# Who splits the keys of the first attention, and three moves in VectorE's order

## The chip, the cores and the metric

The kernel runs on one core of a Trainium2 chip. The metric is the device time of one execution in microseconds (us), as the median over runs. A profiled execution gives a trace beside it: for every instruction its engine, start and duration, and what ended the idle time before it. The engines are TensorE (PE; its weight loads are PEld), VectorE (DVE), ScalarE (ACT), GpSimd (POOL) and SyncE (SP, which here only issues DMAs).

## The reference

Two blocks of attention and mixture of experts, on 8 batches of 256 tokens of width 128. Cut to its outline:

```python
x: (8, 256, 128) float32;  ctx: (8, 256, 128) float32

def _layernorm(x): (x - mean) / sqrt(var + 1e-5)          # over the last axis

def _L0_xattn_ref(q, k, v, Wq, Wk, Wv, bv, Wo, bo):       # first attention: 16 heads of 8
    qh, kh = q @ Wq.T, k @ Wk.T                           # k = v = ctx
    vh = v @ Wv.T + bv
    scores = qh @ kh.T / sqrt(8)
    mask = jnp.triu(ones((Sq, Sq)), k=0).at[0, 0].set(False)
    probs = softmax(where(mask, -inf, scores))
    return (probs @ vh) @ Wo.T + bo

def _L0_ffn_ref(x, ...):  # rmsnorm, causal rotary attention (16 heads of 4, latent width 64),
    ...                   # then 8 experts of width 256, the 2 best of each token
def _L1_xattn_ref(...):   # second cross attention: rotary, 16 heads of 8, no mask
def _L1_ffn_ref(...):     # 8 experts of width 512, queues of bounded capacity
    ...
x = x + _L0_xattn_ref(_layernorm(x), ctx, ctx, ...)
x = x + _L0_ffn_ref(_layernorm(x), ...)
x = x + _L1_xattn_ref(_layernorm(x), ctx, ctx, ...)
x = x + _L1_ffn_ref(_layernorm(x), ...)
```

## The kernel before

The program is written engine by engine. Each engine has its own instruction list, and semaphores are the only order between engines. It runs three attention stages, called `a0` (first attention), `f0` (the causal attention in the first expert layer) and `a1` (second cross attention), with an expert stage after `f0` and after `a1`.

**Steps.** An attention stage walks the 8 batches in a software pipeline (`run_batches`). The step of batch b works on five batches at once: `d` = b-1 (outputs: divide by the softmax sum, project, add to X), `b` (transposed scores, exponentials, masks, values), `m` = b+1 (row maxima of the scores), `f` = b+2 (queries: transpose, project, split) and `g` = b+3 (layer norm statistics, and in `a0` the projected keys). Steps run from b = -3 to b = 8, so that the first steps have no `m`, `b` or `d`, and those from b = 5 on have no `g`. `d` and `g` are both there in the steps b = 1 to 4 only. In `a0` and `a1` all steps are unrolled; in `f0` steps 1 to 4 are a hardware loop, whose semaphore values come from registers.

**Banks.** All matrix products that go through a general PSUM bank take one of the three banks `W0` to `W2` in the fixed order of `seq` in class `Layer`. PE waits (`claim`) until the engine named there has emptied what lay in the bank before. In `a0` a full step has 22 entries: xT, Q0, m, qk, o1, S0, S1, S2, Q1, o2, S3, S4, S5, o3, v, S6 to S9, kk, S10, S11. So Q0 of a step takes the bank that kk (the keys of batch g, `project_keys`, L1617) had in the step before, S2 takes the bank of o1, and Q1 that of S0.

**Keys.** A float32 product is made from bfloat16 matmuls by splitting each operand into three bfloat16 parts (high, middle, low). The keys' three parts are written to DRAM (`k_parts`) and fetched back in another layout (`KS`), by SP in `stack_keys` (L476 stores, L482 fetches; ahead of the first of them it copies selection rows between the buffers of `KS`, L580, once the rows are set by `pick_maxima`, L1511). ACT makes the high part (`high_keys`, L897, at the end of its step); it may not do so before the six stores of the batch before have landed (`k_out`). In `a0` DVE then forms the remainder from the same PSUM bank (`keys`, L1116, the last thing in its step), and POOL the middle and low part at the start of the next step (L628, L630). In `a1`, which rotates its keys, POOL forms the remainder itself (L624).

**VectorE's order in a step** (`step` in `attention_dve`): `empty_q(m, 0)` (L1172), `empty_m(b)` (L1208, L1209), in `f0` and `a1` `rotate(f)`, `statistics(g)` (L1077 to L1083), `norm_out(d)` (L1214, L1219), the row maxima (L1189) with `empty_q(m, 1)`, `add_out(d)` and `normalise(g)` between them, `minus_max(m)`, `keys(g)`. In `a0`'s step b = -2 the constant setup follows `keys(g)`: `pick_maxima`, then `split_biases` (L1523 to L1529), which waits for the small constants' DMAs.

**The other engines around it.** PE starts a step with `turn_x(f)` (L1573), `turn_parts(Q, 0)` (L1652), `turn_m(b)`, `project_qk(f)`, `scores(b, 0)` and `(b, 1)` (L1705, L1707), `turn_out(d)` (L1740, fills o1), then S0, S1 and S2 of `row_scores` (L1674, L1677), Q1, `scores(b, 2)`, `turn_norm(d)`, `scores(b, 3)`, `values(b, 0)` (L1728). POOL's step is `split_keys(f)`, `deviations(g)` (L602; in `f0` five operations, L602 to L612; it needs DVE's `statistics(g)`), the masks 0 and 1 (L690 and L692 in `a0`, L695 in `f0`), and so on; `values(b, 0)` needs masks 0 and 1.

Of the kernel before, what the change touches and what calls it, by code (L numbers as in the profile page):

```python
# [21 lines left out]
ALU = mybir.AluOpType  # L22
ACT = mybir.ActivationFunctionType
# [3 lines left out]
B, S, D = 8, 256, 128  # L27
# [10 lines left out]
MROW = 96  # L38
SLOTS = 3
K_TERMS = (0, 1, 2, 0, 1, 0)  # L40
K_SPLITS = {"a0": 2, "a1": 4}
STORES = 2
CAPACITY = 640
QT = CAPACITY // P
# [8 lines left out]
class Layer:  # L53


    def __init__(self, name, hd, causal, rope, ctx):
        self.name, self.hd, self.causal, self.rope, self.ctx = name, hd, causal, rope, ctx
        self.scale = float(hd) ** -0.5
        self.width = H * hd
        self.stack = TERMS * hd  # L60
        self.per_group = MROW // self.stack
        self.groups = H // self.per_group

        self.maxima = []
        for h8 in (0, H // 2):
            if causal:
                self.maxima += [(h, 4, 0, P) for h in range(h8, h8 + H // 2, 4)]
                self.maxima += [(h, 2, 1, S) for h in range(h8, h8 + H // 2, 2)]
            else:
                self.maxima += [(h, 2, i, S) for i in range(TPB) for h in range(h8, h8 + H // 2, 2)]  # L70
        half = len(self.maxima) // 2
        self.late = rope and ctx

        self.quad = self.groups // 2
        self.stacked = ctx
        turned = not ctx
        seq = [("xT", "f", "act"), ("Q0", "w", "dve")] + ([] if ctx else [("cT", "f", "act")])
        seq += [("m", "b", "dve")] + ([("K0", "w", "act")] if turned else [])  # L80
        seq += [("qk", "f", "dve" if rope else "act"), ("o1", "d", "dve")]
        seq += [(f"S{n}", "w", "dve") for n in range(half // 2)]
        seq += [("Q1", "w", "dve")] + ([("K1", "w", "dve")] if turned else []) + [("o2", "d", "act")]
        seq += [(f"S{n}", "w", "dve") for n in range(half // 2, half)]
        seq += [("o3", "d", "dve"), ("v", "w", "act")]
        cut = half + half * 2 // 3
        seq += [(f"S{n}", "w", "dve") for n in range(half, cut)] + ([] if turned else [("kk", "k", "dve")])
        seq += [(f"S{n}", "w", "dve") for n in range(cut, 2 * half)]
        self.seq = seq
        self.bank = {n: t % NW for t, (n, _, _) in enumerate(seq)}  # L90
        self.part = {n: p for n, p, _ in seq}
        self.who = {n: e for n, _, e in seq}

        self.cols = 384 if causal else 512
# [144 lines left out]
def program(nc, x, ctx_in, w_square, biases, g1, g2, w_down, w_qk, w_v, w_up, router, w1, w2, w3,  # L239
            gate_w, c_fc, c_proj, consts, rope_tables, turns, bias_columns, head_masks, token_rows, block_out, k_parts, out):  # L240

    with ExitStack() as stack:
# [73 lines left out]
        k_part = sb("k_part", [P, PARTS, S], BF16)  # L316
        q_s, k_s, k_t, k_rest = [T.rearrange("p i w -> p (i w)") for T in (qk_s[:, 0], qk_s[:, 1], qk_t[:, 1], rest[:, 1])]
# [81 lines left out]
        k_high, k_split, k_out = [sem(n) for n in ("k_high", "k_split", "k_out")]  # L399
# [5 lines left out]
        for L in LAYERS:  # L405
            names = [
                "ln", "rstd", "xn",
                "w_ready", "w_act", "w_dve",
                "f_ready", "f_act",
                "d_ready", "d_act", "d_dve",  # L410
                "b_ready", "b_dve",
                "high", "split",
                "max",
                "st", "exp", "pv",
                "ot", "norm"]

            names += ["k_ready", "k_dve"] if L.ctx else ["u"]

            names += ["f_dve", "rope", "qk"] if L.rope else []
            A[L.name] = {n: sem(f"{L.name}_{n}") for n in names}  # L420
# [36 lines left out]
        def earlier(L):  # L457
            return 0 if L.name == "a0" else B

        def k_at(L, f, k):  # L460
            return (2 * B if L.rope else 0) + K_SPLITS[L.name] * f.idx + k

        def stack_keys(sp, L, f):

# [125 lines left out]
        def attention_pool(pool, L):  # L590
# [28 lines left out]
            def split_keys(f):  # L619

                n = K_SPLITS[L.name]
                pool.wait_ge(k_high, earlier(L) + f.idx + 1)
                if L.rope:
                    pool.tensor_tensor(k_rest, k_s, k_part[:, 0], ALU.subtract).then_inc(k_split, 1)  # L624
                    pool.wait_ge(k_split, k_at(L, f, 2))
                else:
                    pool.wait_ge(s["k_dve"], f.of(1, 1))
                pool.tensor_copy(k_part[:, 1], k_rest).then_inc(k_split, 1)  # L628
                pool.wait_ge(k_split, k_at(L, f, n - 1))
                pool.tensor_tensor(k_part[:, 2], k_rest, k_part[:, 1], ALU.subtract).then_inc(k_split, 1)  # L630
# [207 lines left out]
        def attention_act(act, L):  # L838
# [49 lines left out]
            def high_keys(f):  # L888

                if L.rope:  # L890
                    act.wait_ge(k_split, k_at(L, f, 1))
                    src = k_s
                else:
                    src = item(f, "kk")[:, 0:S]
                if earlier(L) + f.idx:
                    act.wait_ge(k_out, 16 * STORES * PARTS * (earlier(L) + f.idx))
                act.activation(k_part[:, 0], src, ACT.Copy).then_inc(k_high, 1)  # L897

            def empty_v(m):

# [158 lines left out]
        def attention_dve(dve, L, order):  # L1059
# [42 lines left out]
            def keys(f):  # L1102

                bank = item(f, "kk")
                if L.rope:
                    if not f.first():
                        dve.wait_ge(k_split, k_at(L, f, 0))
                    for half_of, (to, col) in enumerate(((k_s, 0), (k_t, 1))):
                        last = dve.scalar_tensor_tensor(to, bank[:, half_of * S:(half_of + 1) * S], bias_cols[:, col:col + 1],
                                                        turn_t[:, half_of, :], ALU.add, ALU.mult)  # L1110
                    last.then_inc(s["k_dve"], 1)
                    return
                if not f.first():
                    dve.wait_ge(k_split, k_at(L, f, 0))
                dve.wait_ge(k_high, earlier(L) + f.idx + 1)
                dve.tensor_tensor(k_rest, bank[:, 0:S], k_part[:, 0], ALU.subtract).then_inc(s["k_dve"], 1)  # L1116

            def rotate_queries(f):

# [91 lines left out]
            def norm_out(d):  # L1211

                v = item(d, "o1")[:].rearrange("p (n g u c) -> p n g u c", g=4, u=2, c=16)
                dve.reciprocal(r_den[:], v[:, :, :, :, 8]).then_inc(s["norm"], 1)  # L1214
                dve.wait_ge(s["norm"], d.of(1, 1))
                dst = o_tok[:].rearrange("p i w -> p (i w)")[:, 0:TPB * w].rearrange(
                    "p (n u g d) -> p n g u d", u=2, g=4, d=hd)
                for u in range(2):
                    last = dve.tensor_tensor(dst[:, :, :, u, :], v[:, :, :, u, 0:hd],  # L1219
                                             bcast(r_den[:, :, :, u], 3, hd), ALU.mult)  # L1220
                last.then_inc(s["d_dve"], 1)
# [8 lines left out]
            def step(at):  # L1230
                m, f, d, g = at.m, at.f, at.d, at.g
                half = len(L.maxima) // 2
                if m:
                    empty_q(m, 0)
                if at.b:
                    empty_m(at.b)
                if f and L.rope:
                    rotate(f)
                if g and not L.late:
                    statistics(g)  # L1240
                if d:
                    norm_out(d)
                if m:
                    maxima(m, 0, half // 2)
                    empty_q(m, 1)
                    if not L.stacked:
                        empty_k(m)
                if g and L.late:
                    statistics(g)
                if m:  # L1250
                    maxima(m, half // 2, half)
                if d:
                    add_out(d)
                if m:
                    maxima(m, half, half + half // 2)
                if g:
                    normalise(g)
                if m:
                    maxima(m, half + half // 2, half + half * 2 // 3)
                if g and L.late:  # L1260
                    keys(g)
                if m:
                    maxima(m, half + half * 2 // 3, 2 * half)
                    minus_max(m)
                if g and L.stacked and not L.late:
                    keys(g)
                if L.name == "a0" and f and f.first():

                    pick_maxima(dve)
                    dve.wait_ge(loaded["small"], 16 * N_SMALL)  # L1270
                    split_biases(dve)
# [810 lines left out]
```

## Time and profile before

| | |
|---|---|
| median of 3 runs | 904.08 us (903.55 to 904.76) |
| the profiled execution | 898.16 us, its span 896.3 us |
| mean granted TensorE clock | 0.878 |
| busy share of the span | PE 72%, DVE 57%, POOL 43%, ACT 38% |
| longest entries of the chain that ended last | DVE row_max L1189 7%, PE OT L1728 7%, PE W L1674 6% |

The profile gives, per engine, the time in which an instruction ran. No engine is busy all the time, so the order of waits between them sets the time. In a row of the timeline the columns are start, duration, engine, line and operation, what is written and read with shapes, the count of merged instructions, and in brackets the idle time of that engine just before, with what ended it. `a0` runs from the start to some 192 us, `f0` from there to some 370 us.

### The profile page before, as it was taken

How to read it: one execution, taken by the hardware profiler on the slowest of the kernel's cores; microseconds unless marked ns; L12 is line 12 of the kernel's file. 1: busy time of each engine (PE TensorE's matmuls, PEld its weight loads, DVE VectorE, ACT ScalarE, POOL GpSimd, SP SyncE). 2: the span in 40 equal slices, each digit the busy share in tenths (PEclk: the TensorE clock that was granted, in tenths of full speed). 3: DMA queues.
4: the chain of work that ended last, by engine and by line, in shares of the span. 5: the costliest groups of instructions: out<-in, count | busy, mean ns of one | idle time of the engine just before them, and what ended most of it. 6: DMA issues, size and time to landing. Idle time of an engine off the chain costs nothing.

```text
span 896.3 us, 16440 instructions
## 1 busy us (share of the span) xinstructions
PE 642.2 (72%) x5505; PEld 432.1 (48%) x5506; DVE 512.1 (57%) x1336; ACT 343.3 (38%) x608; POOL 388.5 (43%) x598
## 2 busy tenths in 40 slices
PE   2478889855888898554787833789999856199970
PEld 1356666524666666342444412455555535166640
DVE  2777776615877886465333343788887745601113
ACT  1145545432466655312433310255545541043320
POOL 3244555334445543424777723233222001467771
PEclk9999999975799999855999975699999985589995
DMA  6523324700000000010111235323333001021115
GB/s 197 101 54 73 66 57 113 265 1 1 1 2 2 0 1 1 1 47 19 49 49 45 49 101 140 65 52 60 63 54 56 8 1 48 21 48 42 46 44 153
DMA packets 45952, 49.19 MB, mean 55 GB/s; under 512 B 7956, under 2 KB 38500, under 8 KB 44286
## 3 DMA queue, kind: packets, MB, share of 16 engines
q1 hardware_dynamic: 40766, 38.86, 17.9%
q0 software_dynamic: 5120, 9.46, 4.0%
q8 instruction: 41, 0.67, 0.3%
q14 instruction: 25, 0.20, 0.1%
HBM read 34.39 MB, written 14.42 MB: 54 GB/s over the span
## 4 chain that ended last, share of the span: by engine, by line
PE 47%; DVE 23%; issue 10%; DMA 7%; POOL 6%; ACT 4%; SPq 3%; POOLq 0%; DVEq 0%; ACTq 0%
DVE row_max L1189 7%; PE OT L1728 7%; PE W L1674 6%; PE ST L1957 3%; PE ST L1913 3%; PE ST L1705 3%; ACT PT L927 3%; PE W L1652 2%; PE W L1677 2%; PE OT L1968 2%; PE W L1968 2%; DMA PT<-token_rows,in_from 1%; POOL PT L690 1%; PE W L1617 1%; DVE QS L1172 1%
## 5 line engine op out<-in xcount | busy, mean ns | idle before, releaser
L1189 DVE TENSOR_REDUCE row_max<-W 128x4 f32<-128x512 f32 (+1 forms) x320 | 205.5, 684 | 67.5 <-PE W L1677 47.4
L1674 PE MATMUL W<-KS,QS 96*128 96x256 bf16 (+1 forms) x768 | 136.2, 270 | 33.1 <-DVE QS L1172 8.5
L927 ACT ACTIVATE PT<-ST,exp_shift 128x768 f32<-128x768 f32 x128 | 110.1, 899 | 49.8 <-PE ST L1707 49.8
L1674 PEld LDWEIGHTS W<-KS,QS 96*128 96x128 bf16 x768 | 72.9, 102 | 75.2 <-issue 19.3
L1728 PE MATMUL OT<-PT,VA 128*32 128x256 f32 (+1 forms) x1536 | 89.1, 349 | 11.2 <-POOL PT L695 5.8
L1705 PE MATMUL ST<-QS,KS 128*128 128x256 bf16 x384 | 82.4, 275 | 9.1 <-DVE QS L1208 7.2
L1677 PE MATMUL W<-const_b 128*128 128x128 bf16 x512 | 86.1, 229 | 0.0
L927 ACT ACTIVATE PT<-ST 128x1024 f32<-128x1024 f32 x64 | 62.8, 1022 | 34.9 <-PE ST L1709 34.7
L1728 PEld LDWEIGHTS OT<-PT,VA 128*32 128x32 f32 x1536 | 40.2, 109 | 47.4 <-issue 10.9
L690 POOL TENSOR_SCALAR_AFFINE_SELECT PT<-PT 128x508 f32<-128x508 f32 x64 | 41.2, 645 | 46.2 <-ACT PT L927 46.1
L695 POOL TENSOR_SCALAR_AFFINE_SELECT PT<-PT 128x512 f32<-128x512 f32 x64 | 40.5, 640 | 42.1 <-ACT PT L927 41.0
L1677 PEld LDWEIGHTS W<-const_b 128*128 128x128 bf16 x512 | 52.6, 103 | 0.8
L771 POOL DMA_INDIRECT PT<-token_rows,in_from x40 | 39.1, 977 | 22.6 <-DVE out_to L1326 11.2
L1652 PE MATMUL W<-const_b,parts 128*96 128x128 bf16 x384 | 36.5, 237 | 16.8 <-DVE rest L1116 11.3
L778 POOL DMA_INDIRECT block_out<-PT,out_to x40 | 40.3, 1008 | 18.3 <-issue 10.8
L1707 PE MATMUL ST<-QS,KS 128*128 128x128 bf16 x256 | 47.4, 221 | 0.0
L1705 PEld LDWEIGHTS ST<-QS,KS 128*128 128x128 bf16 x384 | 37.6, 98 | 19.5 <-DVE QS L1208 10.4
L791 POOL DMA_INDIRECT w_sb<-token_rows,from_row x40 | 38.3, 958 | 19.6 <-issue 11.3
L809 POOL DMA_INDIRECT block_out<-w_sb,to_row x40 | 39.6, 989 | 15.4 <-issue 11.3
L1913 PE MATMUL ST<-w_sb,TT 128*128 x80 | 45.4, 651 | 0.0
L849 ACT ACTIVATE xcT<-W 128x256 f32<-128x256 f32 x24 | 9.2, 384 | 92.8 <-PE W L1573 92.8
L602 POOL TENSOR_TENSOR rstd<-var_eps,half_neg 128x2 f32<-128x2 f32 x24 | 16.9, 703 | 59.2 <-DVE var_eps L1083 59.0
(236 smaller groups left out, 1277.6 us busy)
## 6 DMA issues: line engine op xcount, KB each, us to landing
KS<-k_parts SPq DMA_DIRECT2D x96, 128.0 KB, 3.6
w_sb<-block_out SPq DMA_DIRECT2D x16, 256.0 KB, 4.2
k_parts<-k_part SPq DMA_DIRECT2D x96, 32.0 KB, 1.9
ctxT<-in_ctx SPq DMA_DIRECT2D x16, 128.0 KB, 3.1
w_sb<-in_L_ffn_w SPq DMA_DIRECT2D x2, 1024.0 KB, 6.7
cf_sb<-in_L_ffn_c_fc SPq DMA_DIRECT2D x1, 2048.0 KB, 15.5
token_rows<-tokens SPq DMA_DIRECT2D x8, 256.0 KB, 2.3
block_out<-zero_row SPq DMA_DIRECT2D x1, 2048.0 KB, 9.0
```

Source lines behind the costliest of these rows:

```text
L690: pool.affine_select(diagonal[:, :, :, 1:P], diagonal[:, :, :, 1:P], [[0, 2], [0, TPB], [1, P - 1]], ALU.is_gt, 0.0, base=1, channel_multi ...
L695: last = pool.affine_select(diagonal[:, :, :, 0:P], diagonal[:, :, :, 0:P], [[0, 2], [0, TPB], [1, P]], ALU.is_ge, 0.0, base=0, channel_mu ...
L778: pool.indirect_dma_start(block_out, bass.IndirectOffsetOnAxis(ap=out_to[b.ring][:], axis=0), block_y[b.ring], None, bounds_check=CHOICES ...
L927: act.activation(PT[p % 4][:, :, 0:L.cols], ST[p % 2][:, :, 0:L.cols], ACT.Exp, bias=exp_shift[:] if L.causal else 0.0, scale=L.scale).the ...
L1189: dve.tensor_reduce(row_max[:, i, h:h + k], bank[:, 0:k * t].rearrange("p (h t) -> p h t", t=t), AX.X, ALU.max).then_inc(s["w_dve"], 1)
L1652: last = pe.transpose(bank[0:MROW, g * S + i * P:g * S + (i + 1) * P], whole(parts[m.par])[:, c:c + MROW] if L.stacked else parts[m.par][: ...
L1674: last = pe.matmul(bank[:, j * t:(j + 1) * t], QS[m.par][0:MROW, h // L.per_group, i * P:(i + 1) * P], KS[L.slot(m)][0:MROW, h, 0:t], star ...
L1677: last = pe.matmul(bank[:, j * t + i * P:j * t + (i + 1) * P], ident_b, masks[:, mask_of(L, i), :], start=False, stop=True)
L1705: last = pe.matmul(bank[:, 0:S], KS[L.slot(b)][:, h, 0:P], rhs, start=True, stop=True)
L1707: last = pe.matmul(bank[:, S:S + P], KS[L.slot(b)][:, h, P:S], rhs[:, P:S], start=True, stop=True)
L1728: last = pe.matmul(OT[32 * g:32 * g + 32, (q // 2) * S + lo:(q // 2 + 1) * S], VA[b.par][:, j, h, :], PT[(h // 2) % 4][:, h % 2, src:src + ...
L1913: pe.matmul(ST[b.par][:, 0, :], block_xT[b.par], w13_sb[:, bass.ds(expert["up"], 1), :], start=True, stop=True)\
```

## The change

Four edits. In `a0` ACT, right after the high part, copies the keys' bank in float32 to `k_s` (a second activation of 128x256), and that, not DVE, now frees the bank (`k_act` takes the place of `k_dve`). POOL forms the remainder from `k_s` in SBUF, ahead of the middle and low part, so `a0` has three POOL operations for a batch of keys instead of two. DVE's `keys(g)` is gone from `a0`, so that in step b = -2 the setup comes right behind `normalise(g)`, ahead of the second batch's keys. And in `a0` and `f0` `norm_out(d)` stands ahead of `statistics(g)`; `a1` takes its statistics elsewhere and keeps its order.

```diff
--- before.py
+++ after.py
@@ -38,7 +38,7 @@
 MROW = 96
 SLOTS = 3
 K_TERMS = (0, 1, 2, 0, 1, 0)
-K_SPLITS = {"a0": 2, "a1": 4}
+K_SPLITS = {"a0": 3, "a1": 4}
 STORES = 2
 CAPACITY = 640
 QT = CAPACITY // P
@@ -84,7 +84,7 @@
         seq += [(f"S{n}", "w", "dve") for n in range(half // 2, half)]
         seq += [("o3", "d", "dve"), ("v", "w", "act")]
         cut = half + half * 2 // 3
-        seq += [(f"S{n}", "w", "dve") for n in range(half, cut)] + ([] if turned else [("kk", "k", "dve")])
+        seq += [(f"S{n}", "w", "dve") for n in range(half, cut)] + ([] if turned else [("kk", "k", "dve" if rope else "act")])
         seq += [(f"S{n}", "w", "dve") for n in range(cut, 2 * half)]
         self.seq = seq
         self.bank = {n: t % NW for t, (n, _, _) in enumerate(seq)}
@@ -414,7 +414,7 @@
                 "st", "exp", "pv",
                 "ot", "norm"]
 
-            names += ["k_ready", "k_dve"] if L.ctx else ["u"]
+            names += ["k_ready", "k_dve" if L.rope else "k_act"] if L.ctx else ["u"]
 
             names += ["f_dve", "rope", "qk"] if L.rope else []
             A[L.name] = {n: sem(f"{L.name}_{n}") for n in names}
@@ -458,7 +458,7 @@
             return 0 if L.name == "a0" else B
 
         def k_at(L, f, k):
-            return (2 * B if L.rope else 0) + K_SPLITS[L.name] * f.idx + k
+            return (3 * B if L.rope else 0) + K_SPLITS[L.name] * f.idx + k
 
         def stack_keys(sp, L, f):
 
@@ -620,11 +620,10 @@
 
                 n = K_SPLITS[L.name]
                 pool.wait_ge(k_high, earlier(L) + f.idx + 1)
-                if L.rope:
-                    pool.tensor_tensor(k_rest, k_s, k_part[:, 0], ALU.subtract).then_inc(k_split, 1)
-                    pool.wait_ge(k_split, k_at(L, f, 2))
-                else:
-                    pool.wait_ge(s["k_dve"], f.of(1, 1))
+                if not L.rope:
+                    pool.wait_ge(s["k_act"], f.of(1, 1))
+                pool.tensor_tensor(k_rest, k_s, k_part[:, 0], ALU.subtract).then_inc(k_split, 1)
+                pool.wait_ge(k_split, k_at(L, f, n - 2))
                 pool.tensor_copy(k_part[:, 1], k_rest).then_inc(k_split, 1)
                 pool.wait_ge(k_split, k_at(L, f, n - 1))
                 pool.tensor_tensor(k_part[:, 2], k_rest, k_part[:, 1], ALU.subtract).then_inc(k_split, 1)
@@ -895,6 +894,10 @@
                 if earlier(L) + f.idx:
                     act.wait_ge(k_out, 16 * STORES * PARTS * (earlier(L) + f.idx))
                 act.activation(k_part[:, 0], src, ACT.Copy).then_inc(k_high, 1)
+                if not L.rope:
+                    if not f.first():
+                        act.wait_ge(k_split, k_at(L, f, -2))
+                    act.activation(k_s, src, ACT.Copy).then_inc(s["k_act"], 1)
 
             def empty_v(m):
 
@@ -1110,10 +1113,6 @@
                                                         turn_t[:, half_of, :], ALU.add, ALU.mult)
                     last.then_inc(s["k_dve"], 1)
                     return
-                if not f.first():
-                    dve.wait_ge(k_split, k_at(L, f, 0))
-                dve.wait_ge(k_high, earlier(L) + f.idx + 1)
-                dve.tensor_tensor(k_rest, bank[:, 0:S], k_part[:, 0], ALU.subtract).then_inc(s["k_dve"], 1)
 
             def rotate_queries(f):
 
@@ -1236,10 +1235,10 @@
                     empty_m(at.b)
                 if f and L.rope:
                     rotate(f)
+                if d:
+                    norm_out(d)
                 if g and not L.late:
                     statistics(g)
-                if d:
-                    norm_out(d)
                 if m:
                     maxima(m, 0, half // 2)
                     empty_q(m, 1)
@@ -1262,8 +1261,6 @@
                 if m:
                     maxima(m, half + half * 2 // 3, 2 * half)
                     minus_max(m)
-                if g and L.stacked and not L.late:
-                    keys(g)
                 if L.name == "a0" and f and f.first():
 
                     pick_maxima(dve)
```

## Rows read from the trace of the kernel before

**Rows 1.** Instructions on the keys' parts: min/median/max ns, and who waited, in us, times.
```profile
L628 POOL CAST k_part<-rest x16: 390/396/2442, 15.2 to 685.7; 128x256 bf16<-128x256 f32 x16
...
L624 POOL TENSOR_TENSOR rest<-qk_s,k_part x8: 665/667/672, 552.2 to 685.0; 128x256 f32<-128x256 f32 x8
...
  PE W L1652: 11.3, 7
```

**Rows 2.** Timeline of DVE, first steps of `a0`.
```profile
26.45 0.42 DVE L1116 TENSOR_TENSOR rest<-W,k_part 128x256 f32<-128x256 f32 x1 [8.18 <-ACT k_part L897]
26.90 2.29 DVE L1511 COPY KS<-const_b 32x4096 bf16<-32x4096 bf16 x1
...
34.78 0.69 DVE L1172 COPY QS<-W 96x1024 bf16<-96x1024 bf16 x1
```

**Rows 3.** Timeline of ACT, first steps.
```profile
25.93 0.38 ACT L897 ACTIVATE k_part<-W 128x256 bf16<-128x256 f32 x1 [8.48 <-DMA k_parts<-k_part]
```

**Rows 4.** Timeline of PE, first steps.
```profile
26.93 1.09 PE L1652 MATMUL W<-const_b,parts 128*96 128x128 bf16 x8 [7.85 <-DVE rest L1116]
...
35.62 0.27 PE L1674 MATMUL W<-KS,QS 96*128 96x128 bf16 x1 [6.64 <-DVE QS L1172]
...
46.68 0.44 PE L1573 MATMUL W<-const_f,xn 128*128 128x128 f32 x2 [0.79 <-DVE row_max L1189]
```

**Rows 5.** Timeline of SP's DMA issues, first steps.
```profile
22.50 3.67 SPq L482 DMA_DIRECT2D KS<-k_parts  x3
29.22 1.22 SPq L580 DMA_DIRECT2D KS<-KS  x2
...
38.39 3.99 SPq L482 DMA_DIRECT2D KS<-k_parts  x3
```

**Rows 6.** DMA issues from 25.5 to 27 us: count, KB each, us to landing.
```profile
KS<-k_parts SPq DMA_DIRECT2D x1, 128.0 KB, 2.7
```

**Rows 7.** Timeline of all engines, a full step of `a0` (b = 3).
```profile
103.03 0.38 ACT L849 ACTIVATE xcT<-W 128x256 f32<-128x256 f32 x1 [1.77 <-PE W L1573]
...
103.58 0.65 PE L1652 MATMUL W<-const_b,parts 128*96 128x128 bf16 x8 [0.58 <-DVE rest L1116]
...
106.32 0.49 DVE L1077 BATCH_NORM_STATS2 stats<-X 128x6 f32<-128x128 f32 x2
...
107.44 0.36 DVE L1214 RECIPROCAL r_den<-W 128x32 f32<-128x32 f32 x1
...
107.48 0.69 POOL L602 TENSOR_TENSOR rstd<-var_eps,half_neg 128x2 f32<-128x2 f32 x1 [2.68 <-DVE var_eps L1083]
...
108.24 1.88 DVE L1189 TENSOR_REDUCE row_max<-W 128x4 f32<-128x512 f32 x3
...
109.51 0.20 POOL L692 TENSOR_SCALAR_AFFINE_SELECT PT<-PT 128x4 f32<-128x4 f32 x1
...
110.94 0.86 PE L1728 MATMUL OT<-PT,VA 128*32 128x256 f32 x16
```

**Rows 8.** Timeline of DVE, the first step of `a0` without statistics (b = 5).
```profile
144.79 0.36 DVE L1214 RECIPROCAL r_den<-W 128x32 f32<-128x32 f32 x1 [0.49 <-PE W L1740]
```

**Rows 9.** Timeline of DVE, a full step of `f0` (b = 1).
```profile
251.49 0.49 DVE L1077 BATCH_NORM_STATS2 stats<-X 128x6 f32 x2 [0.45 <-DVE qk_t L1154]
...
252.52 0.36 DVE L1214 RECIPROCAL r_den<-W 128x32 f32<-128x32 f32 x1
...
253.19 1.88 DVE L1189 TENSOR_REDUCE row_max<-W 128x4 f32<-128x512 f32 x3
```

**Rows 10.** Timeline of POOL, `f0`, steps b = 1 (first two rows) and 2.
```profile
252.75 0.70 POOL L602 TENSOR_TENSOR rstd<-var_eps,half_neg 128x2 f32<-128x2 f32 x1 [0.91 <-DVE var_eps L1083]
...
255.02 1.23 POOL L695 TENSOR_SCALAR_AFFINE_SELECT PT<-PT 128x512 f32<-128x512 f32 x2
...
274.16 1.24 POOL L695 TENSOR_SCALAR_AFFINE_SELECT PT<-PT 128x512 f32<-128x512 f32 x2
```

**Rows 11.** Timeline of PE, the same step of `f0`.
```profile
256.49 0.86 PE L1728 MATMUL OT<-PT,VA 128*32 128x256 f32 x16 [0.20 <-POOL PT L695]
```

## The prediction

> **What bounds the kernel now.** I read the chain that ended last, then the waits on the parts of the keys, and then the timelines of single steps. No engine fills the span. In `a0` the chain returns in every step to one seam: row maxima, the remainder of the keys on DVE, Q0's transposes on PE, DVE's copy of Q0. Q0 needs the bank of the keys, and PE waited 11.3 us for DVE's remainder there, 7 times [rows 1]. These are two cases. In the step b = -1 alone it waited 7.85 us [rows 4]; in a full step 0.58 us [rows 7].
>
> The first case is a chain of queues. ACT may not write the second high part until the first batch's stores have landed, and sat 8.48 us for it, to 25.93 [rows 3]. DVE, whose next instruction was the remainder, sat 8.18 us with it, from 18.27 [rows 2]. Behind that stood pick_maxima and the split of the biases, which need nothing of these keys: they ran from 26.90 to 34.75, and only then came the copy of Q0 at 34.78 [rows 2], S0 at 35.62 [rows 4]. SP, too, stood before its copy of selection rows from 26.17 to 29.22, as it needs pick_maxima [rows 5].
>
> **First steps.** With the remainder gone from DVE, pick_maxima starts when DVE is free. That was 18.27; some 0.3 later now, since GpSimd has a subtraction of 0.667 [rows 1] ahead of the reciprocal roots that `normalise` needs, and no DVE remainder of 0.42 before it. Setup takes 34.75 - 26.90 = 7.85 us [rows 2], so it ends near 26.4. It is now under ACT's wait. Q0 needs the keys' bank: high part at 25.93 as before [rows 3], one more copy (0.38, priced as the high part, same bank and width), so about 26.65 where it was 26.93 [rows 4]. Q0's transposes of 1.09 end at 27.75, DVE's copy follows (it started with no wait at 34.78, and S0 came 0.84 later), and S0 can run at 27.77 + 0.84 = 28.6. The keys allow that: the last fetch of the first batch is issued at about 25.9 and lands 2.7 later [rows 5, 6], 28.6. S0 was at 35.62 [rows 4]: **7.0 us less**. Bounds: 7.9, the whole setup, and 3.0, if not DVE but the key transfers set the next step (third rival).
>
> What is late next: the second batch's stores. SP's selection copies come at 26.2 and not 29.22, so its chain gains 3.0; its last fetch, issued some 0.4 before the end at 42.38 [rows 5], comes near 39.0 and not 42.0, and ACT's third high part and copy then end near 39.75. PE's next Q0 is due after `turn_x`, which stood at 46.68 for 0.44 [rows 4]: 46.68 + 0.44 - 7.0 = 40.1. It holds by 0.35 us, the thinnest cover in this sum.
>
> GpSimd's split of the first queries meets the moved copy. One cast took 2.442 us against a median of 0.396 [rows 1], where the row of DVE's copy lies over it [rows 2]. That costs 2.05 us once, now near 18.5, and its result is due at 26.65: nothing. Without that cover it would cost up to 2.05.
>
> **Full steps of `a0`.** In the step of rows 7, PE waited 0.58 for the remainder. ACT's second copy is done some 0.8 after the start of the high part, while ACT waits 1.77 for the next transposes: nothing, or 0.38 a step without that wait. GpSimd's subtraction, 0.667 by the row of `a1` [rows 1], lies in a wait of 2.68 for DVE's statistics [rows 7]: nothing, bounded by 7 x 0.667 = 4.7 us if that wait were gone. So Q0, its copy, `empty_m`, the first scores all come 0.58 earlier.
>
> Then the third edit takes it back. `norm_out` needs o1, which PE turns only after the scores that `empty_m` allows. In step b = 5, without statistics, DVE stood 0.49 before it [rows 8]. In the steps b = 1 to 4 the statistics fill that hole: 106.32 to 107.44, no wait [rows 7]. Put `norm_out` first, and the hole is open: DVE is free at 106.32 - 0.58 = 105.74, o1 is there at 106.23; `norm_out` takes 108.24 - 107.44 = 0.80, the statistics 1.12, and the maximum of S0 starts at 108.15, where it was 108.24. PE may run S2 earlier, but Q1 behind it waits for the bank of S0, so nothing follows from that. Each of these 4 steps gains 0.1 (bounds: 0 and 0.58). Steps b = 0 and b = 5 lack one of the two and keep 0.58 each; in b = 6 the bank before Q0 is not of keys. **0.58 x 2 + 0.1 x 4 = 1.6 us less.** The later statistics delay GpSimd's root and masks: they end 109.71 - 107.44 = 2.3 after the statistics, thus 108.15 + 2.3 = 110.4, and `values(b, 0)` needs them at 110.94 - 0.1 [rows 7]: covered by 0.4.
>
> **Full steps of `f0`.** Here the cover is missing. GpSimd waits for the statistics (0.91), then runs five operations and masks 0 and 1, which end at 256.25 [rows 10]; `values(b, 0)` starts at 256.49, with 0.20 of idle put down to that mask [rows 11]. In step b = 2 the masks end at 275.40 [rows 10], and the values start 0.05 later. So this chain is as late as PE's own in all four steps. DVE was free at 251.04 and began the statistics at 251.49 [rows 9]. With `norm_out` first (taking 253.19 - 252.52 = about 0.7 [rows 9], its start perhaps 0.2 after 251.04) the statistics start near 252.1 and end 0.6 later than before. The row maxima behind both stand where they were, as the sum on DVE is the same. PE's list has no idle behind `values(b, 0)` until the last masks of the step, so what it starts late stays late: 0.4 in the steps with 0.2 of slack (b = 1, 3), 0.6 in the others. **2.0 us more** (bounds: 0, if PE has a slack that I don't see, and 4 x 0.8 = 3.2).
>
> The sum: -7.0 - 1.6 + 2.0 = -6.6. Against the profiled span of 896.3 us (898.16 for the execution) that makes 889.7. The median of the runs, 904.08, stands 5.9 us above that execution; the stretches at stake are waits in the order of single steps, so I take the difference over as it is: 904.08 - 6.6 = **897.5 us**.
>
> **Rivals.** (1) The reorder costs nothing: all six `a0` steps keep 0.58 and `f0` loses none. -7.0 - 6 x 0.58 = -10.5: 893.6. For it: the bank of o1 comes free a microsecond earlier. Against: Q1 waits for S0, not S2. (2) Forecast's mechanism with GpSimd bare: its subtraction is exposed, 7 x 0.667 = 4.7, no gain to speak of: -6.6 + 4.7 = -1.9, 902.2. Against: 2.68 us of wait [rows 7]. The Trainium skill, GPSIMD Engine Reference, section Engine selection, speaks against this edit: two-input elementwise work belongs on VectorE, GpSimd being about twice as slow. By that rule, twice the 0.42 of DVE's row [rows 2] is an estimate of 0.85 a time, 5.9 us bare and a time of 903.4; the row of the very shape says 0.667. (3) The key transfers set the second step: the first steps gain only SP's 3.0 us, or the setup waits for the small constants, which its second part needs. -3.0 - 1.6 + 2.0 = -2.6: 901.5. For it: 0.35 us of cover. Against: 26.17 is when SP is free, and nothing of DVE holds it then. (4) Slower: late masks. If the statistics behind `norm_out` reach GpSimd a full 1.9 us later (0.8 and 1.1) in the eight steps with both and `values(b, 0)` follows in each: 8 x 1.9 = 15.2 less the 7.0 and 1.2 of the other steps, +7.0: 911. It decides from 8.2 / 8 = 1.0 us a step; I see 0.6 in four. (5) The change does not do what it says, as other waits hold the first steps: same time.
>
> **Chances.** Forecast 0.60, with its own range of 895.5 to 899.8; rival 1 0.13; rivals 2 and 3 0.17; rival 4 0.06; rival 5 0.04. The range of 8 in 10 takes half of rival 1 and most of 2 and 3: 894.5 to 902.0. Faster by over 0.2% (1.8 us, about what a measurement of this kernel can tell): 0.60 + 0.13 + 0.14 = 0.87; within 0.2%: 0.07; slower: 0.06.
>
> **What would show it.** S0 of the first maxima near 28.6; setup from about 18.5 without a wait; Q0 of step 0 near 40.1, waiting for no keys. In full `a0` steps no wait of Q0 for a remainder, but a wait of some 0.5 of `norm_out` for o1, and a period that is hardly shorter. In `f0` a wait of 0.4 to 0.6 of `values(b, 0)` for the masks. I would be wrong if S0 stood past 30, if those `f0` waits are absent, or if the small constants land after 20.9.

## The result, and the profile after

The changed kernel takes 891.86 us (median of 4 runs, 889.8 to 894.57) against 903.9 (903.55 to 904.76) beside it: a ratio of 0.9867, interval 0.9839 to 0.9895, or 12.0 us less (9.5 to 14.5). Two later comparisons of the same two kernels gave 0.9891 and 0.9885, 9.8 and 10.4 us. Forecast were 6.6 us less, 897.5, with a range of 894.5 to 902.0: the direction was right, the gain was larger than the range allowed. The profiled execution took 892.44 us, its span 890.7.

The first steps of VectorE answer to [rows 2].

```profile
18.29 2.71 DVE L1508 COPY KS<-const_b 32x4096 bf16<-32x4096 bf16 x1
...
25.60 0.87 DVE L1526 SCALAR_TENSOR_TENSOR bias_parts<-PT,const_f,TT 3x640 bf16<-3x640 bf16 x1
28.08 0.69 DVE L1171 COPY QS<-W 96x1024 bf16<-96x1024 bf16 x1 [1.61 <-PE W L1649]
```

ScalarE [rows 3], with its new copy at L900, TensorE [rows 4] and SP's issues [rows 5] in the same stretch:

```profile
26.17 0.39 ACT L896 ACTIVATE k_part<-W 128x256 bf16<-128x256 f32 x1 [8.76 <-DMA k_parts<-k_part]
26.45 0.38 ACT L900 ACTIVATE qk_s<-W 128x256 f32<-128x256 f32 x1
...
39.29 0.39 ACT L896 ACTIVATE k_part<-W 128x256 bf16<-128x256 f32 x1 [3.90 <-DMA k_parts<-k_part]
39.57 0.38 ACT L900 ACTIVATE qk_s<-W 128x256 f32<-128x256 f32 x1
```

```profile
26.88 1.09 PE L1649 MATMUL W<-const_b,parts 128*96 128x128 bf16 x8 [7.81 <-ACT qk_s L900]
...
28.92 0.26 PE L1671 MATMUL W<-KS,QS 96*128 96x128 bf16 x1
...
39.77 0.44 PE L1570 MATMUL W<-const_f,xn 128*128 128x128 f32 x2 [0.78 <-DVE row_max L1188]
40.04 0.61 PE L1649 MATMUL W<-const_b,parts 128*96 128x128 bf16 x8
```

```profile
26.45 1.22 SPq L580 DMA_DIRECT2D KS<-KS  x2
...
35.66 3.87 SPq L482 DMA_DIRECT2D KS<-k_parts  x3
```

The setup runs from 18.29 to 26.47, nearly all of it under ScalarE's wait that ends at 26.17, and S0 starts at 28.92, with no idle time before it, instead of 35.62 after 6.64. The second batch's transfers come earlier too, and ScalarE's third high part and copy are done at 39.95, just before Q0 of step 0 at 40.04.

A full step of the first attention, b = 3, to be laid beside [rows 7]: VectorE, TensorE, then GpSimd.

```profile
93.77 0.68 DVE L1188 TENSOR_REDUCE row_max<-W 128x2 f32<-128x512 f32 x1
94.49 0.30 DVE L1195 TENSOR_SCALAR m_tok<-row_max 128x32 bf16<-128x32 f32 x1
94.82 0.43 DVE L1197 TENSOR_TENSOR max_hi<-row_max,m_tok 128x32 f32<-128x32 f32 x1
...
95.43 0.69 DVE L1171 COPY QS<-W 96x1024 bf16<-96x1024 bf16 x1
...
96.50 0.95 DVE L1208 COPY QS<-W 32x1536 bf16<-32x1536 bf16 x1
97.95 0.36 DVE L1213 RECIPROCAL r_den<-W 128x32 f32<-128x32 f32 x1 [0.49 <-PE W L1737]
...
98.75 0.47 DVE L1080 BATCH_NORM_STATS2 stats<-X 128x6 f32<-128x128 f32 x2
...
99.73 1.88 DVE L1188 TENSOR_REDUCE row_max<-W 128x4 f32<-128x512 f32 x3
```

```profile
94.51 0.44 PE L1570 MATMUL W<-const_f,xn 128*128 128x128 f32 x2
94.79 0.61 PE L1649 MATMUL W<-const_b,parts 128*96 128x128 bf16 x8
```

```profile
94.09 0.66 POOL L625 TENSOR_TENSOR rest<-qk_s,k_part 128x256 f32<-128x256 f32 x1
94.82 0.40 POOL L627 CAST k_part<-rest 128x256 bf16<-128x256 f32 x1
...
99.90 0.69 POOL L602 TENSOR_TENSOR rstd<-var_eps,half_neg 128x2 f32<-128x2 f32 x1 [3.90 <-DVE var_eps L1086]
```

Q0 follows the transposes of x 0.28 us after their start. Before it was 1.02, from the row below, which stands just ahead of [rows 7], to Q0 at 103.58:

```profile
102.56 0.44 PE L1573 MATMUL W<-const_f,xn 128*128 128x128 f32 x2
```

`norm_out` waits 0.49 for o1, as forecast. The period of a full step, taken from the start of o1's transposes to the next, is 18.55 us where it was 19.00.

A full step of the causal attention, b = 1, beside [rows 9 to 11], one row each of GpSimd and TensorE:

```profile
243.72 0.70 POOL L602 TENSOR_TENSOR rstd<-var_eps,half_neg 128x2 f32<-128x2 f32 x1 [1.42 <-DVE var_eps L1086]
```

```profile
247.45 0.86 PE L1725 MATMUL OT<-PT,VA 128*32 128x256 f32 x16 [0.87 <-POOL PT L694]
```

The values now wait 0.87 for the masks instead of 0.20. The four looped steps take 19.75, 19.42, 19.67 and 19.47 us where they took 19.18, 18.91, 19.21 and 18.97, by the starts of o1's transposes again.

### The profile page after: what moved, and what is told of

It reads as the page before. It is cut to its first block, busy times and chain, and to the rows that moved or that the text cites. A ratio compares the mean times of both kernels' runs of the same rounds, so it can differ in the third digit from the quotient of the medians.

```text
span 890.7 us, 16440 instructions
## 1 busy us (share of the span) xinstructions
PE 644.6 (72%) x5505; PEld 435.2 (49%) x5506; DVE 509.9 (57%) x1328; ACT 345.6 (39%) x616; POOL 393.7 (44%) x606
## 4 chain that ended last, share of the span: by engine, by line
PE 47%; DVE 21%; issue 10%; DMA 7%; POOL 7%; ACT 4%; SPq 3%; POOLq 0%; DVEq 0%; ACTq 0%
PE OT L1725 7%; DVE row_max L1188 6%; PE W L1671 5%; PE ST L1954 3%; PE ST L1702 3%; PE ST L1910 3%; ACT PT L930 3%; POOL PT L694 2%; PE W L1674 2%; PE OT L1965 2%; PE W L1649 2%; PE W L1965 2%; POOL PT L689 1%; PE W L1614 1%; DMA PT<-token_rows,in_from 1%
## 5 line engine op out<-in xcount | busy, mean ns | idle before, releaser
L790 POOL DMA_INDIRECT w_sb<-token_rows,from_row x40 | 38.3, 957 | 19.6 <-issue 11.3
L808 POOL DMA_INDIRECT block_out<-w_sb,to_row x40 | 39.5, 988 | 16.0 <-issue 11.3
L602 POOL TENSOR_TENSOR rstd<-var_eps,half_neg 128x2 f32<-128x2 f32 x24 | 16.9, 703 | 61.1 <-DVE var_eps L1086 59.0
```

## The experiments

Each kernel was timed in turn with the kernel before on the same chip, and one execution of each was traced; e10_before is a single execution. A "first step" below is the time from S0 to the next transposes of x, and "periods" are those of the steps b = 1 to 4.

**One part at a time.** Before unchanged; before with the setup alone ahead of `keys(g)`; before with the reorder alone; the change without the reorder.

```diff
# e2_setup, on before
+                if L.name == "a0" and f and f.first():
+                    pick_maxima(dve)
+                    ...
                 if g and L.stacked and not L.late:
                     keys(g)
# e3_reorder, on before (e4_no_reorder: the reverse, on the change)
+                if d:
+                    norm_out(d)
                 if g and not L.late:
                     statistics(g)
-                if d:
-                    norm_out(d)
```

> The kernel before, unchanged, for a second trace. Theory A (the change is worth what its two attention stages show, about 7.5 us between the traces, and the rest of the 12 us between the medians lies where nothing was changed): ratio 1.00, and a span near 902 us whose first attention and causal attention end where they did (192 and 370 us), with some 5 us more behind 370. Rival (the shown trace was a lucky one in the attention stages): the extra 5 us stand ahead of 370 us.

Measured: 903.8, ratio 1.0009 (0.9993 to 1.0024), but the trace has a first step of 12.78 us, where that of the shown trace is 11.06; its span is 901.9. Of the 5.6 us by which this span is longer, 3.0 stand ahead of the last looped step of `f0` (its transposes of x start at 326.24 instead of 323.29) and 2.6 behind it, so each of the two theories has about half.

> The kernel before with the setup alone moved ahead of the second batch's keys; DVE still forms the remainder and statistics stay ahead of the division. Forecast's mechanism: S0 near 28.7 instead of 35.6, the wait of Q0 for the remainder stays 0.58 in each full step, so 6.9 us less than before and about 5 us more than the changed kernel's gain leaves out. Rival 3 of the prediction (key transfers set the next step): 3 us less. If the gain of 12 comes from the setup in ways not seen: 10 or more.

Measured: 895.83, ratio 0.9926 (0.9902 to 0.995), 6.7 us less; S0 at 29.59, first step 11.26, the periods of `a0` 19.0 as before.

> The kernel before with the division ahead of the statistics alone. Forecast's mechanism: in f0 four steps lose 0.5 each, in a0 the hole of 0.49 ahead of the division opens in four steps, less some 0.1 by overlap: 2.0 + 4 x 0.4 = 3.6 us slower. Rival 1 (the reorder costs nothing or helps): 0 or faster.

Measured: 905.46, ratio 1.0033 (1.0018 to 1.0049), 3.0 us more; periods 19.32 (0.32 more) and 19.69, 19.41, 19.67, 19.46 (0.5 more): 4 x 0.32 + 4 x 0.5 = 3.3.

> The changed kernel with statistics put back ahead of the division. Forecast's mechanism: f0 gets back 2.0 us, and the four full steps of a0 gain 0.3 to 0.4 each: 3.3 us faster than the changed kernel, some 15 less than before. Rival 1: no difference to the changed kernel.

Measured: 891.14, ratio 0.9885 (0.9857 to 0.9912); periods 18.22 in the first attention, and 19.26, 18.90, 19.17, 18.97 in the causal one. So the keys' part gives 0.78 us a step, and the reorder takes 0.33 of it back and adds 0.5 in the causal attention. The time does not show this: some 15 us less than before were expected, 10.4 were measured, no more than the change itself has in its comparisons.

**The change again, its reorder in one stage, a better place for the statistics, and a worse one for GpSimd's split.** e6 and e7 edit VectorE's step, e8 GpSimd's step on top of e4_no_reorder.

```diff
# e6_f0_old, on the change
-                if d:
+                if d and L.name == "a0":
                     norm_out(d)
                 if g and not L.late:
                     statistics(g)
+                if d and L.name != "a0":
+                    norm_out(d)
# e7_early_stats, on the change: a0 as before the reorder; f0 as follows
+                if g and L.name == "f0":
+                    statistics(g)
                 empty_m(at.b) ... rotate(f)
+                if g and L.name == "a0":
+                    statistics(g)
                 if d:
                     norm_out(d)
-                if g and not L.late:
-                    statistics(g)
# e8_late_split, on e4_no_reorder
+                if at.f and L.stacked and not L.rope:
+                    split_keys(at.f)         # behind split_copies, not first
```

> The changed kernel again, for its size on more runs and a second trace. Theory A (four terms: first maxima 7.0 earlier; 1.7 more in the first step in those executions in which the kernel before has TensorE at its low level for longer there; 2.5 in the steps of a0; 2.1 lost in f0): 9 us less than before, between 7.4 and 9.5, and a first step of some 11 us as in the trace already seen. Rival (12 us, the first comparison, is the true size): 11 us or more, with a stage shorter that none of these terms names.

Measured: 892.73, ratio 0.9891 (0.9873 to 0.991), periods as in the first trace.

> The changed kernel with statistics ahead of the division in f0 alone. Forecast's mechanism: the periods of f0's four full steps fall back from 19.4 to 19.7 to 18.9 to 19.2, 2.0 us faster than the changed kernel; a0 keeps its 18.55. Rival 1: no difference.

Measured: 892.03, ratio 0.9868 (0.9846 to 0.9889), 0.7 us under e5_after: the first two looped steps are back at 19.25 and 18.89, the last two took 20.29 and 20.36, at a granted clock of 0.92. With such a clock in two steps this trace settles nothing for the total.

> The order of before in a0, and in f0 statistics ahead of the maxima's transposed copy and of the rotation, so that GpSimd has them some 1 us earlier than in the kernel before. If GpSimd's chain of root and masks sets the start of f0's values, as forecast, the f0 steps fall below 18.9 to 19.2, by up to 0.8 each where PE then has nothing else to wait for: 3 us less than the version with statistics put back, 14 less than before. If PE's own list is as late as that chain, as the 0.2 of slack suggests, less than 1 us.

Measured: 885.04 (883.95 to 886.93), ratio 0.9793 (0.9777 to 0.9809), the fastest of all: 18.7 us less than before, where 14 were expected. Periods 18.22, and 18.30, 18.05, 18.39, 18.08; the four looped steps are 3.5 us shorter than in e4_no_reorder, and where the rest lies stays open. GpSimd and TensorE in step b = 1 of the causal attention:

```profile
240.80 0.72 POOL L640 TENSOR_TENSOR qk_s<-qk_s,qk_t 128x256 f32<-128x256 f32 x1 [4.05 <-DVE qk_t L1153]
241.48 0.70 POOL L602 TENSOR_TENSOR rstd<-var_eps,half_neg 128x2 f32<-128x2 f32 x1
```

```profile
245.21 0.86 PE L1727 MATMUL OT<-PT,VA 128*32 128x256 f32 x16
```

The root at L602 waits for nothing now, nor do the values at L1727. The chain of statistics, roots and masks was the seam of this step, and moving the statistics ahead of the copies, not behind `norm_out`, opens it.

> The version with statistics put back, and GpSimd's split of a0's keys moved behind masks 2 and 3 of the step. Theory: VectorE's two small operations of the row maxima take 0.30 and 0.43 in the changed kernel (0.18 and 0.19 before) because GpSimd's subtraction runs beside them; moved away, they take 0.18 and 0.19 again. If the growth has another cause they stay at 0.30 and 0.43. The time may suffer, as the keys' stores come some 8 us later in the step.

Measured: 902.04, ratio 0.9979 (0.9961 to 0.9998). Moved behind masks 2 and 3, GpSimd's split of the keys lets the copy of the next keys wait, and Q0 with it. The waits from 60 to 140 us (who waits for whom: us in total, times, longest) in e8:

```profile
PE W L1651 <- ACT qk_s L902: 6.2, 4, 2.3
```

The small addition on VectorE (count, then min/median/max ns, then first and last start), in the change:

```profile
L1197 DVE TENSOR_TENSOR max_hi<-row_max,m_tok x6: 192/430/434, 76.3 to 166.0; 128x32 f32<-128x32 f32 x6
```

The same addition in e8:

```profile
L1199 DVE TENSOR_TENSOR max_hi<-row_max,m_tok x6: 191/192/193, 60.8 to 160.8; 128x32 f32<-128x32 f32 x6
```

So Q0 waits 6.2 us in four steps where it waited for nothing, and the addition is back at the 0.19 us that it took in before (L1198, median 193 ns).

**TensorE's level in the first step.** e9 runs two matmuls ahead of the idle time seven times (each counts twice in the trace, x28 for x4), e10 is before once more.

```diff
# e9_busy_pe, on before, in project_qk
-                    for i in range(TPB):
+                    for i in list(range(TPB)) * (7 if L.name == "a0" and f.idx == 1 else 1):
```

> Before, with nothing of the change; only the two query-projection matmuls of the second batch, which stand just ahead of TensorE's idle time before S0, run seven times into the same bank (same result). Theory (the first step of before is long in most executions because TensorE idles 6.64 us ahead of S0 and then runs at its low level): the filler shortens that idle time, S0 stays at 35.9 (at most 0.5 later), the high level is there within 4 us of S0, the first step from S0 to the next transposes of x takes 11.0 to 11.3 us instead of 12.8, and the time is 1.5 us under before. Rival (the level has no part in it, or the filler does not change it): 12.8 us for the step and the same time as before.

Measured: 902.18, ratio 0.9987 (0.9973 to 1.0), 1.2 us less with an interval that reaches to nothing, so the trace has to carry this one: S0 at 36.40, first step 10.88 us.

> Before once more, for a third trace of it. Theory: as in the second trace, TensorE is at its low level for some 9 us after S0, the first step takes 12.8 us, and the trace shown with the kernel (3.4 us, 11.06) is the exception. Rival: 11.1 us, and the second trace was the exception.

Measured: first step 12.80, span 901.7. TensorE in e10, then e9 (duration in the second column):

```profile
35.83 0.26 PE L1674 MATMUL W<-KS,QS 96*128 96x128 bf16 x1 [6.64 <-DVE QS L1172]
35.89 0.31 PE L1677 MATMUL W<-const_b 128*128 128x128 bf16 x1
36.00 0.31 PE L1674 MATMUL W<-KS,QS 96*128 96x128 bf16 x1
...
45.39 0.22 PE L1677 MATMUL W<-const_b 128*128 128x128 bf16 x1
```

```profile
28.59 5.78 PE L1601 MATMUL W<-w_T,xcT 128*128 128x128 f32 x28
36.40 0.22 PE L1674 MATMUL W<-KS,QS 96*128 96x128 bf16 x1 [2.03 <-DVE QS L1172]
36.45 0.22 PE L1677 MATMUL W<-const_b 128*128 128x128 bf16 x1
36.51 0.22 PE L1674 MATMUL W<-KS,QS 96*128 96x128 bf16 x1
...
37.17 0.31 PE L1677 MATMUL W<-const_b 128*128 128x128 bf16 x1
...
40.68 0.22 PE L1677 MATMUL W<-const_b 128*128 128x128 bf16 x1
```

In e10 the matmuls of 128 columns start 0.107 us apart, which is the 1.2 GHz level, until 45.39; from there 0.058 apart, at 2.4 GHz. In e9, after 2.03 us of idle time instead of 6.64, S0 starts at the upper level, which it does in none of the four traces with the idle time of 6.64 (three of before, and e3_reorder). From 37.17 to some 40.5 the matmuls are at the lower level, with a granted clock of 0.64 (36 to 40 us), and still the first step is 1.9 us shorter than in e10, while S0 stands 0.6 later. In all 15 traces the length of the first step goes with the time at the lower level: 9.3 to 9.6 us behind S0 give 12.8, and 1.3 to 4.3 us give 10.7 to 11.3.

**The two open sizes again.** e11 repeats e6; e12 and e13 put the change and the change without the reorder side by side on one chip.

> The change with the reorder in the first attention alone, as e6_f0_old, whose trace had two steps at a granted clock of 0.92. Theory (the reorder costs the causal attention 2.0 us): at a granted clock of 1.00 its steps are 19.2, 18.9, 19.2, 19.0 us, and the time is 2 us under the change. Rival (the reorder costs it nothing that counts): steps of 19.7, 19.4, 19.7, 19.5 or the same time as the change.

Measured: 891.1, ratio 0.9872 (0.985 to 0.9893); at a granted clock of 1.00 the looped steps take 19.26, 18.90, 19.16, 18.96, so 2.0 us less in these four. Of the 2 us under the change that were expected in the time, the ratios (0.9872, against 0.9891 and 0.9885 for the change) give 1.2 to 1.7, which is within their intervals.

> The changed kernel once more, beside e13_no_reorder. Theory: step periods of 18.55 us in the first attention and 19.7, 19.4, 19.7, 19.5 in the causal one, 10 to 11 us under before. Rival: the same, as the kernel is the same.

Measured: 892.59, ratio 0.9885 (0.9865 to 0.9904), 10.4 us less; periods 18.55, and 19.85, 19.43, 19.67, 19.48.

> The changed kernel with the statistics ahead of norm_out again, as e4_no_reorder. Theory (the reorder costs 4 x 0.33 + 4 x 0.5 = 3.3 us): periods of 18.22 us and 19.2, 18.9, 19.2, 19.0, and a time 3.3 us under e12_after. Rival (the later work takes back what the steps lose, as the medians of e4_no_reorder and e5_after suggest): the same periods, and a time within 1 us of e12_after.

Measured: 889.77, ratio 0.9859 (0.9836 to 0.9881): 2.8 us under e12_after, near the 3.3 of the periods (18.22, and 19.26, 18.90, 19.17, 20.36, the last at a granted clock of 0.92). VectorE in the step b = 3, for the rows of the change above:

```profile
95.60 0.95 DVE L1208 COPY QS<-W 32x1536 bf16<-32x1536 bf16 x1
96.59 0.48 DVE L1080 BATCH_NORM_STATS2 stats<-X 128x6 f32<-128x128 f32 x2
...
97.70 0.36 DVE L1213 RECIPROCAL r_den<-W 128x32 f32<-128x32 f32 x1
...
98.50 1.87 DVE L1188 TENSOR_REDUCE row_max<-W 128x4 f32<-128x512 f32 x3
```

From the start of the last copy to that of the maximum it is 2.90 us here and 3.23 in the change, 0.33 more. The hole behind the copy is 0.46 longer in the change (0.50 against 0.04), and the statistics take 0.13 less ahead of the maximum (98.75 to 99.73) than ahead of `norm_out` (96.59 to 97.70).

## Why the prediction was wrong in size

**First steps, S0: held.** Forecast at 28.6, 7.0 us less. In three traces of the change it is at 28.92, 29.09 and 29.35, in three of before at 35.62, 35.95 and 35.83: 6.7 less in the mean. e2_setup, which moves the setup alone, has it too, so the place of the setup is what does it. The thin cover held by 0.09 us instead of 0.35: 39.95 against 40.04.

**The first step after S0: missing from the sum.** I read how long TensorE idled before S0 [rows 4], and took only the delay from it. Two of three traces of before, and e3_reorder, which keeps the old first steps, have a first step of 12.8 us; only the trace I had shows 11.06. In the traces with the setup moved it is 10.7 to 11.3, 10.85 to 10.96 in the change. So in three of four traces with the old first steps the idle time costs another 1.9 us, which the change gains and the one trace hid. That TensorE's lower level behind the idle time is the cause rests on the rows of the matmuls and on e9_busy_pe: busy work in that idle time, with nothing of the change, brings the 10.88. That is one trace, beside a time only 1.2 us less, and one trace of before is short without it. Here failed the step "I take the difference over as it is": the shown execution lay 5.9 us under the median, and 1.7 of that stood in this very stretch. The forecast has no term for it, and it measured 1.9 us.

**Full steps of `a0`: mis-sized.** This is the second step that failed: "Each of these 4 steps gains 0.1" was 0.58 less 0.49. It is 0.45, by 0.78 (e4_no_reorder, e13_no_reorder: 19.00 to 18.22) less 0.33. The 0.58 in brackets ahead of Q0 was too small a price: it counts from the end of the transposes before, which overlap their successor when nothing holds it. Start to start, Q0 gains 1.02 - 0.28 = 0.74. And the wait of 0.49 is there, but costs 0.33 (e13_no_reorder). With the steps around them, the shown pair of traces gains 3.1 us from the start of step b = 0 to the last of o1's transposes in `a0`, where I had 1.6; 4 x 0.35 = 1.4 of the 1.5 between them is this error.

**Full steps of `f0`: the total held.** 2.0 forecast; periods 0.57, 0.51, 0.46 and 0.50 longer, 2.0 together, and given back by e11_f0_old. The late masks are the mechanism, as forecast, and e7_early_stats confirms it from the other side. The slack that was to make it 0.4 in b = 1 and 3 and 0.6 in b = 2 and 4 did not show, so that the exact total is in part luck.

**The sum.** -6.7 - 1.9 - 3.1 + 2.0 = -9.7, against 9.8, 10.4 and 12.0 in the three comparisons. The step periods agree to 0.1 us between traces. The terms of the start do not: the stretch of the 3.1 takes 142.1, 142.1 and 143.2 us in the traces of before and 139.0, 138.5 and 139.1 in those of the change, so it is worth 3.0 to 4.7, and the granted clock differs there (from 40 to 44 us it is 0.59 in the shown trace of the change, 1.00 in e5_after). What made the first comparison 1.6 to 2.2 us better than the others was not found; its interval reaches to 9.5.

**Rivals.** The first (no cost of the reorder) came nearest to the time, 893.6, for the wrong reason: the reorder costs 3 us (e3_reorder, e13_no_reorder). The second (GpSimd bare) fell: GpSimd waits 3.90 for the statistics after its three operations, and e8_late_split shows that it does decide once the split comes late. The third, fourth and fifth fell with the rows above; half a microsecond of late masks in the four steps of `f0` is all there is.

## What to carry to other kernels

Price a wait by the distance between two starts with and without it, not by the idle time in brackets alone. Where a change takes away idle time of TensorE, look in more than one execution at how long its matmuls run afterwards, since what an idle stretch costs can lie behind it. And where a reorder opens a hole on one engine and lengthens a chain on another, look for the early end of that chain: the statistics wanted to go up, ahead of the copies (885.04), not down.

## What the runs showed of the hardware

**An idle TensorE came back at its lower level, and stayed there for different times.** After the same 6.64 us of idle time, the matmuls of before ran at 1.2 GHz for 3.4 us in the shown trace, and for 9.3 and 9.5 in the two others (9.6 in e3_reorder). The granted clock of these stretches reads 1.00, so the level shows only in the rows of the matmuls:

```profile
36.00:40.00 4.00, 3.98 (x33) 3.27 (x32) 3.23 (x9) 0.00 (x0) 2.61 (x4) 1.00 0.84 139
```

That is e10_before, 36 to 40 us, with 33 matmuls and 3.98 us busy; the clock is the column ahead of the DMA share. What decides between 3.4 and 9.5 is open. In e9_busy_pe, from 37 to 41 us, the same lower level comes with a granted clock of 0.50 to 0.74.

**A granted clock of 0.92 costs a looped step of `f0` over a microsecond.** In e13_no_reorder, steps 3 and 4 (start, end and length, then the busy time of TensorE, its weight loads, VectorE, ScalarE and GpSimd; the clock stands ahead of the last two columns):

```profile
277.00:296.20 19.20, 16.63 (x203) 11.99 (x202) 15.37 (x44) 11.86 (x22) 10.10 (x20) 1.00 0.00 0
296.20:316.50 20.30, 17.84 (x202) 12.83 (x201) 15.35 (x44) 11.88 (x22) 10.13 (x20) 0.92 0.00 0
```

The other engines did the same work in the same time; TensorE took 1.2 us more. Step 4 takes 20.36 us here and 18.97 at a granted clock of 1.00 (e4_no_reorder).

**GpSimd's split of the keys stretches VectorE's small operations beside it.** In four of the six steps in the row of L1197 the addition of 128x32 takes 0.43 us instead of 0.19, and the product ahead of it (L1195) 0.30 instead of 0.18. The product lies beside GpSimd's subtraction at L625, the addition beside its cast at L627 (94.82 for both in the step shown). In the two other steps no cast lies beside the addition, and it takes 0.19; with the split moved away (e8_late_split) both are back in all six. The Trainium skill, SBUF — State Buffer, section Who interferes with whom, says that a VectorE instruction with two inputs in SBUF contends with a GpSimd instruction that reads SBUF; for the addition the trace agrees, 0.43 us beside the cast. What this stretch costs the step was not tried by itself.
